# New instruction lists for every engine in a cross-attention and mixture-of-experts kernel, and a wait of GpSimd for the gates

## The chip, the cores and the metric

The kernel runs on one core of one Trainium2 chip. The metric is the device time of one execution in microseconds (us), the median of several runs. Five engines work side by side, each through its own list of instructions in order: TensorE (PE, matrix products and transpositions into PSUM), VectorE (DVE), ScalarE (ACT), GpSimd (POOL) and SyncE (SP, which here issues transfers). They meet only at semaphores.

## The reference

512 tokens of 128 values (two batches of 256) pass two stages:

```python
x = x + attention(layernorm(x), ctx, ctx)      # ctx: 512 rows per batch; scores times a scale per key, taken from 4 rows of the query
m = layernorm(x)
a = m + n1 + (n1 @ mix_w + mix_b)              # n1 = layer_norm(m, g1, be1)
n2 = layer_norm(a, g2, be2)
weights = top-2 of softmax(n2 @ router_w), over 8 experts
x = x + a + sum over e of weight[e] * (silu(n2 @ w1[e] + b1[e]) @ w2[e] + b2[e])
```

The hidden layer of an expert has 512 values. Everything is float32.

## The kernel before

Tokens stand in four tiles of 128 (i = 0 to 3, two to a batch b). The lists take them in the order 1, 0, 3, 2.

*Front.* Eight rows of x give the scale of each key. `scale_key(b, j)` multiplies a tile of 128 context rows by it on VectorE, ScalarE or GpSimd; TensorE turns the scaled tiles (`turn_key`) and the centred queries (`make_query`, `turn_query`); ScalarE copies the turned keys of a batch out of PSUM (`keys_turned`). `scores(i)` multiplies them. The query isn't divided by its deviation: VectorE's `row_max(i)` (L694) multiplies the scores by `rstd0`, which GpSimd makes as a power of -1/2 in `x_rstd(b)` (L341), and finds the extreme; `softmax(i)` on ScalarE takes the exponential. The probabilities are turned (`turn_probs`, `probs_turned`), `attend(i)` multiplies them by the context, `attended(i)` on VectorE makes x1. Both norms that follow are folded into one pair of roots (`rstd1_of`), a product with prepared mix weights (`prepare_mix`, `mix`) and `make_zb`, `make_x2`. `make_u2(i)` normalizes for the experts, `turn_u2` turns it, `n2_high(b)` and `n2_turned(b)` copy it out of PSUM.

The prepared mix weights need `mixw1` = mix_w plus one on the diagonal (`mix_and_one`, GpSimd), `scale_mix` (times g1) and the turned constants (`turn_constants`, `constants_turned`).

*Experts.* The products are made in three passes of a split float32: each value is a rounded high part and the low rest. `first_high(e)` and `second_high(e)` round the weights w1 and w2 of expert e on VectorE or ScalarE; `first_low(e)` (L365) and `second_low(e)` (L369) on GpSimd subtract and write the rest. A chunk n (0 to 31) is 128 of the hidden values of expert n // 4 for all 512 tokens. `hidden(n)` is three products of 128x512, `silu(n)` on ScalarE the activation, `high_part(n)` on ScalarE and `low_part(n)` on VectorE (L819) split it, and `project(n)` is three products with w2. The hidden layer of chunks 0 to 4 is done by halves (`early_high(n, b)`, `early_low(n, b)`), so that batch 0 can start ahead of batch 1. The last expert's second product goes another way (`project_last`).

Waits among the chunks: hidden(n) from 7 on writes a bank that an earlier chunk used and waits for its low_part (hidden(7) for 1, hidden(8) for 2, hidden(9) for 3, hidden(10) for 4, hidden(11) for 7 low parts). Project(n) waits for high_part(n) and low_part(n), project(4) for 5 low parts ahead of its first product.

*Router.* `logits(b)` on TensorE; on VectorE `route_top`, `route_largest`, `route_inverse`, `route_gates`, `route_match`, `route_weights`; on ScalarE `router_silu`. The weights are turned by TensorE (`turn_weights`, which also waits for six low parts, since it writes chunk 5's bank), copied (`route_turned`) and sent out and back by SP to be spread over the partitions. `weigh(e)` multiplies an expert's output by them, GpSimd adds the experts up.

*Residual.* `shifted(i)` (ScalarE or GpSimd) and `residual(i)` (GpSimd) make what is added at the end; `shift1_of(b)` on VectorE comes ahead of them.

The order of work is written out by hand as a list of calls at the end of each engine's block. Which engine makes an item and in which order is also told to the waits, by tables such as `kvs_made`: `made(kvs_made, (b, j))` gives the semaphore and the count to wait for. `keep_warm` issues products of ones that nobody reads. GpSimd's list before was:

```python
            scale_key(0, 2)
            mix_and_one()
            x_rstd(1)
            x_rstd(0)
            first_low(0)
```

## Time and profile before

| | |
|---|---|
| median of 3 runs | 73.37 us (73.31 to 73.42) |
| the profiled execution | 73.27 us, of which the span of the engines is 71.40 |
| TensorE busy | 66.7 us, 93% |
| VectorE, ScalarE, GpSimd busy | 53.7, 51.0, 38.9 us |

The span runs from the first instruction to the last; the profiled execution's own time holds 1.87 us more around it. The share of an engine is an average over stages of different kinds: the attention front, in which the engines hand small tiles to each other, and the experts.

### The profile page before, as it was taken

What the parts mean: (1) busy time and instruction counts of PE and PEld (TensorE: products, weight loads), DVE (VectorE), ACT (ScalarE), POOL (GpSimd) and SP (SyncE); (2) the same over time, 40 slices, a digit from 0 to 9 for tenths busy, and PEclk for the clock granted to TensorE, in tenths of its full rate; (3) what the DMA queues carried; (4) which work ended last, traced back from release to release, by engine and by line L of the source; (5) the groups of instructions that cost most, each with busy time, mean ns of one, the idle gap of its engine ahead of it and who ended that gap; (6) DMA issues with size and microseconds to landing.
All of it is one profiled execution on the core that took longest, in us unless ns stands there. A gap on an engine that the chain in (4) does not pass through costs nothing.

```text
span 71.4 us, 1232 instructions
## 1 busy us (share of the span) xinstructions
PE 66.7 (93%) x354; PEld 51.7 (72%) x354; DVE 53.7 (75%) x164; ACT 51.0 (71%) x107; POOL 38.9 (54%) x47
## 2 busy tenths in 40 slices
PE   5979999999789999999999999999999999999960
PEld 2156437999369998876777888888888887889950
DVE  2379399789998877999883998999894396605580
ACT  3447457999972399999999899988788878430000
POOL 5433733693943499991719996029939115680000
PEclk9999999999999999999999999999999999999999
DMA  0864799999950000000005897000000000000013
GB/s 2 259 191 130 191 338 313 319 333 335 335 170 19 0 0 0 0 0 0 0 9 180 315 261 258 22 0 0 5 0 0 0 0 0 0 9 5 0 39 108
DMA packets 9267, 7.41 MB, mean 104 GB/s; under 512 B 728, under 2 KB 7340, under 8 KB 9260
## 3 DMA queue, kind: packets, MB, share of 16 engines
q1 hardware_dynamic: 8444, 6.93, 31.9%
q10 hardware_dynamic: 816, 0.39, 1.9%
q8 instruction: 3, 0.05, 0.3%
q14 instruction: 4, 0.03, 0.1%
HBM read 7.04 MB, written 0.28 MB: 102 GB/s over the span
## 4 chain that ended last, share of the span: by engine, by line
PE 74%; ACT 9%; SPq 5%; POOL 3%; DMA 2%; issue 2%; DVE 1%; DVEq 0%
PE bank L1058 18%; PE bank L1059 18%; PE bank L1062 18%; PE bank L1101 5%; PE bank L968 4%; PE bank L1013 2%; DMA mixw<-in_L_ffn_mix_w_dram 2%; PE bank L1045 2%; POOL rstd L341 2%; PE bank L1051 2%; ACT L494 2%; PE bank L1046 2%; SPq L290 1%; ACT pT L457 1%; SPq L285 1%
## 5 line engine op out<-in xcount | busy, mean ns | idle before, releaser
L819 DVE TENSOR_TENSOR hidl<-bank,hidh 128x512 fp32r<-128x512 f32 x28 | 19.0, 686 | 5.4 <-ACT hidh L530 5.2
L523 ACT ACTIVATE bank<-bank,const_cols 128x512 f32<-128x512 f32 x28 | 18.6, 684 | 3.2 <-PE bank L1062 2.0
L530 ACT CAST hidh<-bank 128x512 fp32r<-128x512 f32 x27 | 16.2, 615 | 0.1
L365 POOL TENSOR_TENSOR w1l<-w1s,w1h 128x512 fp32r<-128x512 f32 x8 | 10.5, 1311 | 7.0 <-DVE w1h L619 4.9
L426 POOL TENSOR_TENSOR pT<-pT 128x512 f32<-128x512 f32 x5 | 6.5, 1305 | 9.6 <-DVE pT L830 9.4
L1058 PE MATMUL bank<-hidh,w2h 128*128 128x512 f32 x28 | 11.2, 399 | 0.1
L1059 PE MATMUL bank<-hidh,w2l 128*128 128x512 f32 x28 | 11.1, 396 | 0.0
L1062 PE MATMUL bank<-hidl,w2h 128*128 128x512 f32 x28 | 11.1, 396 | 0.0
L1058 PE MATMUL bank<-n2h,w1h 128*128 128x512 f32 x27 | 10.7, 395 | 0.0
L1059 PE MATMUL bank<-n2h,w1l 128*128 128x512 f32 x27 | 10.7, 395 | 0.0
L1062 PE MATMUL bank<-n2l,w1h 128*128 128x512 f32 x27 | 10.6, 392 | 0.0
L369 POOL TENSOR_TENSOR w2l<-w2s,w2h 128x512 fp32r<-128x512 f32 x7 | 9.2, 1324 | 1.9 <-ACT w2h L469 1.9
L830 DVE SCALAR_TENSOR_TENSOR pT<-bank,const_cols,weight_all 128x512 f32<-128x512 f32 x7 | 5.1, 744 | 3.1 <-PE bank L1062 3.1
L1058 PEld LDWEIGHTS bank<-hidh,w2h 128*128 128x128 f32 x28 | 5.3, 188 | 1.8 <-issue 0.6
L964 PE MATMUL bank<-const-bfloat16-1.0 128*128 128x128 bf16 (+1 forms) x22 | 5.8, 352 | 0.8 <-PEq L1239 0.8
L1062 PEld LDWEIGHTS bank<-hidl,w2h 128*128 128x128 f32 x28 | 5.3, 188 | 1.3
L1058 PEld LDWEIGHTS bank<-n2h,w1h 128*128 128x128 f32 x27 | 5.1, 188 | 1.5 <-DVE hidl L819 0.2
L1059 PEld LDWEIGHTS bank<-hidh,w2l 128*128 128x128 f32 x28 | 5.3, 188 | 1.2
L1062 PEld LDWEIGHTS bank<-n2l,w1h 128*128 128x128 f32 x27 | 5.1, 188 | 1.1
L1059 PEld LDWEIGHTS bank<-n2h,w1l 128*128 128x128 f32 x27 | 5.1, 188 | 1.0
L1013 PE MATMUL bank<-kv,pT 128*128 128x128 f32 x32 | 4.2, 278 | 0.0
L523 ACT ACTIVATE probs<-bank,const_cols 128x512 f32<-128x512 f32 x4 | 2.8, 688 | 1.9 <-PE bank L1062 1.9
(132 smaller groups left out, 124.7 us busy)
## 6 DMA issues: line engine op xcount, KB each, us to landing
w1s<-in_L_ffn_w_dram SPq DMA_DIRECT2D x8, 256.0 KB, 5.3
w2s<-in_L_ffn_w_dram SPq DMA_DIRECT2D x8, 256.0 KB, 5.5
weight_all<-weight_rows SPq DMA_DIRECT2D x7, 256.0 KB, 6.1
kv<-in_ctx_dram ACTq DMA_DIRECT2D x1, 256.0 KB, 2.9
xs<-in_x_dram SPq DMA_DIRECT2D x2, 128.0 KB, 3.1
kv<-in_ctx_dram SPq DMA_DIRECT2D x1, 256.0 KB, 3.6
out_dram<-result SPq DMA_DIRECT2D x2, 64.0 KB, 1.6
out_dram<-result ACTq DMA_DIRECT2D x2, 64.0 KB, 1.6
```

What stands on the lines that cost most here:

```text
L365: nc.gpsimd.tensor_tensor(w1l[:, e], w1s[:, e], w1h[:, e].bitcast(F32), ALU.subtract).then_inc(w1l_ready, 1)
L369: nc.gpsimd.tensor_tensor(w2l[:, e], w2s[:, e], w2h[:, e].bitcast(F32), ALU.subtract).then_inc(w2l_ready, 1)
L426: nc.gpsimd.tensor_tensor(acc, acc if e > 1 else y_part[:, 0], y_part[:, e % 2], ALU.add).then_inc(acc_ready, 1)
L523: nc.scalar.activation(activated(n), chunk_ps(n)[:], ACT.Silu, bias=const_cols[:, n:n + 1]).then_inc(hid_ready, 1)
L530: nc.scalar.copy(hidh[:, n % H_BUFS], activated(n)).then_inc(hidh_ready, 1)
L819: nc.vector.tensor_tensor(hidl[:, n % H_BUFS], activated(n), hidh[:, n % H_BUFS].bitcast(F32), ALU.subtract).then_inc(hidl_ready, 1)
L830: nc.vector.scalar_tensor_tensor(out=y_part[:, e % 2], in0=y_ps[e % Y_BANKS][:], scalar=const_cols[:, bias:bias + 1], in1=weight_all[:, e] ...
L964: nc.tensor.matmul(ps[:, 0:columns], ones[:, 0:P], ones[:, 0:columns], start=True, stop=True)
L1013: last = nc.tensor.matmul(attn_ps[i][:, 0:D], pT[:, i, j * P:(j + 1) * P], kv[:, i // TB, j], start=(j == 0), stop=(j == KC - 1))
L1058: nc.tensor.matmul(ps, high, moving_high, start=start, stop=False)
L1059: nc.tensor.matmul(ps, low, moving_high, start=False, stop=False)
L1062: return nc.tensor.matmul(ps, high, moving_low, start=False, stop=stop)
```

## The change

Every engine's list is put in a new order, and the tables of makers and of PSUM banks follow it. Some items change engine (scale_key, query_turned, probs_turned, shifted, scale_mix, second_high, first_high). One wait is new: GpSimd waits for `gate_ready`, which `route_gates` now signals, ahead of first_low(3). TensorE has one warm product more at the start, and fewer or other ones later. No operation's size changes, and the transfers stay as they are.

```diff
@@ -68,14 +68,14 @@
         bank = [stack.enter_context(nc.psum_tensor(f"bank{i}", [P, 512], F32)) for i in range(8)]
-        scale_ps, const_ps, prep_ps = bank[5], bank[7], bank[0]
-        kT_ps = [bank[0], bank[2]]
-        qT_ps = [bank[3], bank[4], bank[1], bank[4]]
-        score_ps = [bank[6], bank[5], bank[4], bank[0]]
-        pT_ps = [(bank[5], bank[2]), (bank[3], bank[7]), (bank[1], bank[2]), (bank[3], bank[5])]
-        attn_ps = [bank[6], bank[1], bank[7], bank[0]]
-        x1T_ps = [bank[4], bank[7], bank[1], bank[5]]
-        mix_ps = [bank[3], bank[6], bank[3], bank[6]]
+        scale_ps, const_ps, prep_ps = bank[5], bank[2], bank[3]
+        kT_ps = [bank[4], bank[7]]
+        qT_ps = [bank[0], bank[1], bank[0], bank[4]]
+        score_ps = [bank[1], bank[6], bank[4], bank[3]]
+        pT_ps = [(bank[7], bank[2]), (bank[5], bank[6]), (bank[4], bank[1]), (bank[7], bank[5])]
+        attn_ps = [bank[0], bank[1], bank[7], bank[6]]
+        x1T_ps = [bank[2], bank[6], bank[2], bank[5]]
+        mix_ps = [bank[3], bank[0], bank[6], bank[4]]
         n2T_ps = [bank[0], bank[4]]
         n2h_ps = [bank[0], bank[3]]
         logit_ps = bank[2]
@@ -218,19 +218,19 @@
         rstd2_made = [(rstd2_by_pool, [1, 0, 3, 2])]
         x1s_by_act = sem("x1s_by_act")
         x1s_by_pool = sem("x1s_by_pool")
-        x1s_made = [(x1s_by_act, [3, 1]), (x1s_by_pool, [2, 0])]
+        x1s_made = [(x1s_by_act, [3]), (x1s_by_pool, [0, 1, 2])]
         pT_tp_by_pe = sem("pT_tp_by_pe")
-        pT_tp_made = [(pT_tp_by_pe, [(1, 1), (1, 0), (0, 0), (0, 1), (3, 0), (3, 1), (2, 1), (2, 0)])]
+        pT_tp_made = [(pT_tp_by_pe, [(1, 0), (1, 1), (0, 0), (0, 1), (3, 1), (3, 0), (2, 0), (2, 1)])]
         kvs_by_dve = sem("kvs_by_dve")
         kvs_by_act = sem("kvs_by_act")
         kvs_by_pool = sem("kvs_by_pool")
-        kvs_made = [(kvs_by_dve, [(0, 1), (1, 2), (1, 3)]), (kvs_by_act, [(0, 0), (0, 3), (1, 0), (1, 1)]), (kvs_by_pool, [(0, 2)])]
+        kvs_made = [(kvs_by_dve, [(0, 1), (1, 3)]), (kvs_by_act, [(0, 0), (0, 2), (1, 0), (1, 2)]), (kvs_by_pool, [(0, 3), (1, 1)])]
         qT_by_dve = sem("qT_by_dve")
         qT_by_act = sem("qT_by_act")
-        qT_made = [(qT_by_dve, [0]), (qT_by_act, [1, 3, 2])]
+        qT_made = [(qT_by_dve, [1, 2]), (qT_by_act, [0, 3])]
         pT_by_dve = sem("pT_by_dve")
         pT_by_act = sem("pT_by_act")
-        pT_made = [(pT_by_dve, [(1, 0), (3, 0)]), (pT_by_act, [(1, 1), (0, 0), (0, 1), (3, 1), (2, 0), (2, 1)])]
+        pT_made = [(pT_by_dve, [(1, 0), (0, 0), (3, 1)]), (pT_by_act, [(1, 1), (0, 1), (3, 0), (2, 0), (2, 1)])]
         x1T_by_act = sem("x1T_by_act")
         x1T_made = [(x1T_by_act, [1, 0, 3, 2])]
         u2_by_dve = sem("u2_by_dve")
@@ -382,11 +383,12 @@
                 pool.wait_ge(*made(x1s_made, i))
                 nc.gpsimd.tensor_tensor(resid[:, i], x1s[:, i], x2[:, i], ALU.add).then_inc(resid_ready, 1)
-            scale_key(0, 2)
+            scale_key(0, 3)
+            scale_key(1, 1)
+            x_rstd(0)
+            x_rstd(1)
+            first_low(0)
             mix_and_one()
-            x_rstd(1)
-            x_rstd(0)
-            first_low(0)
             first_low(1)
             rstd1_of(1)
             mix_constant()
@@ -401,19 +403,22 @@
             pool.wait_ge(n2l_ready[1], 1)
             first_low(2)
             second_low(0)
+            shifted(0)
             second_low(1)
+            shifted(1)
+            shifted(2)
+            residual(0)
+
+            pool.wait_ge(gate_ready, 1)
+            first_low(3)
+            residual(1)
+            residual(2)
             second_low(2)
-            first_low(3)
-            shifted(2)
-            shifted(0)
-            residual(0)
-            first_low(4)
+            residual(3)
             pool.wait_ge(weight_ready, 1)
             second_low(3)
-            residual(1)
+            first_low(4)
             second_low(4)
-            residual(2)
-            residual(3)
             for e in range(1, E - 2):
                 if e + ACT_HIGH < E:
@@ -472,6 +477,11 @@
                 act.wait_ge(const_tp, 1)
                 nc.scalar.copy(const_cols[:], const_ps[:, 0:ROWS]).then_inc(const_ready, 1)
+            def scale_mix():
+                act.wait_ge(const_ready, 1)
+                act.wait_ge(mixw1_ready, 1)
+                nc.scalar.activation(mixwg[:], mixw1[:], ACT.Copy, scale=const_cols[:, G1]).then_inc(mixwg_ready, 1)
+
             def spread_be1():
                 act.wait_ge(const_ready, 1)
                 nc.scalar.activation(be1_wide[:], ident[:], ACT.Identity, bias=const_cols[:, BE1], scale=0.0).then_inc(be1_ready, 1)
@@ -531,64 +541,63 @@
             scale_turned()
             scale_key(0, 0)
-            scale_key(0, 3)
-            query_turned(1)
+            scale_key(0, 2)
+            keys_turned(0)
+            query_turned(0)
             scale_key(1, 0)
-            keys_turned(0)
-            scale_key(1, 1)
-            constants_turned()
+            scale_key(1, 2)
             query_turned(3)
             keys_turned(1)
-            query_turned(2)
+            constants_turned()
             softmax(1)
             softmax(0)
             probs_turned(1, 1)
-            probs_turned(0, 0)
+            softmax(3)
             probs_turned(0, 1)
-            softmax(3)
             spread_be1()
+            second_high(0)
+            scale_mix()
             softmax(2)
-            mix_weights()
             be1_through_mix()
             x1_turned(1)
-            probs_turned(3, 1)
+            mix_weights()
+            probs_turned(3, 0)
+            probs_turned(2, 0)
             x1_turned(0)
-            probs_turned(2, 0)
-            first_high(3)
             probs_turned(2, 1)
+            first_high(2)
             load_silu()
             x1_turned(3)
-            second_high(2)
+            second_high(1)
+            make_u2(1)
             x1_turned(2)
-            make_u2(1)
             n2_high(0)
             n2_turned(0)
-            first_high(2)
             n2_turned(1)
+            second_high(3)
+            first_high(3)
             silu(0)
             silu(1)
+            silu(2)
             high_part(1)
-            silu(2)
             silu(3)
             router_silu()
             high_part(2)
-            shifted(3)
+            high_part(3)
             silu(4)
-            high_part(3)
             high_part(4)
             silu(5)
+            shifted(3)
+            silu(6)
...
@@ -681,11 +690,6 @@
                 dve.wait_ge(*made(pT_tp_made, (i, half)))
                 nc.vector.tensor_copy(pT[:, i, half * 256:(half + 1) * 256], pT_ps[i][half][:, 0:256]).then_inc(pT_by_dve, 1)
-            def scale_mix():
-                dve.wait_ge(const_ready, 1)
-                dve.wait_ge(mixw1_ready, 1)
-                nc.vector.tensor_scalar(mixwg[:], mixw1[:], const_cols[:, G1], None, ALU.mult).then_inc(mixwg_ready, 1)
-
             def row_max(i):
                 dve.wait_ge(*made(score_made, i))
@@ -784,7 +788,7 @@
             def route_gates():
                 wait_step("above_rec")
-                named("gate", nc.vector.tensor_tensor(gate[:], silu_below[:], above_rec[:], ALU.mult))
+                nc.vector.tensor_tensor(gate[:], silu_below[:], above_rec[:], ALU.mult).then_inc(gate_ready, 1)
             def route_match():
                 wait_step("wanted")
@@ -793,6 +797,7 @@
             def route_weights():
                 settle()
+                dve.wait_ge(gate_ready, 1)
                 step(nc.vector.tensor_reduce(gate_sum[:], gate[:], AX_X, ALU.add))
                 step(nc.vector.scalar_tensor_tensor(out=picked[:], in0=below_rest[:, :, 0:E], scalar=0.0, in1=gate[:],
                                                     op0=ALU.is_equal, op1=ALU.mult))
@@ -843,43 +848,44 @@
                 nc.vector.scalar_tensor_tensor(out=resid[:, i], in0=b2_last[:], scalar=weight[:, i, E - 1:E],
                                                in1=resid[:, i], op0=ALU.mult, op1=ALU.add).then_inc(resid_b2_ready, 1)
+            x_stats(1)
+            scale_key(0, 1)
             x_stats(0)
-            scale_key(0, 1)
-            x_stats(1)
             x_aggregate(0)
             make_query(1)
+            make_query(0)
+            scale_key(1, 3)
+            query_turned(1)
+            x_stats(2)
             x_stats(3)
-            x_stats(2)
-            make_query(0)
-            scale_key(1, 2)
             x_aggregate(1)
             make_query(3)
-            scale_key(1, 3)
+            row_max(1)
             make_query(2)
-            query_turned(0)
-            row_max(1)
-            scale_mix()
             first_high(0)
             row_max(0)
+            query_turned(2)
+            recip_sum(1)
             row_max(3)
             probs_turned(1, 0)
-            recip_sum(1)
+            first_high(1)
+            probs_turned(0, 0)
+            row_max(2)
             recip_sum(0)
-            row_max(2)
-            first_high(1)
             attended(1)
+            recip_sum(3)
             x1_stats(1)
             aggregate1(1)
             attended(0)
+            x1_stats(0)
             recip_sum(2)
-            x1_stats(0)
-            probs_turned(3, 0)
             aggregate1(0)
+            probs_turned(3, 1)
             make_zb(1)
-            recip_sum(3)
             make_x2(1)
+            shift1_of(0)
+            x2_stats(1)
             make_zb(0)
-            x2_stats(1)
             attended(3)
             aggregate2(1)
             x1_stats(3)
@@ -903,27 +909,25 @@
             n2_low(0)
             make_u2(3)
             make_u2(2)
-            shift1_of(1)
-            shift1_of(0)
-            second_high(0)
             n2_high(1)
             n2_low(1)
-            second_high(1)
+            low_part(0)
             route_top()
-            low_part(0)
             low_part(1)
-            route_largest()
-            low_part(2)
             route_inverse()
             route_gates()
+            low_part(2)
+            shift1_of(1)
+            route_largest()
             low_part(3)
             route_match()
             low_part(4)
+            route_weights()
             low_part(5)
-            route_weights()
             first_high(4)
             low_part(6)
             route_turned()
+            second_high(2)
             low_part(7)
             low_part(8)
             second_high(4)
@@ -968,6 +972,7 @@
                 return nc.tensor.transpose(dst[:, n * P:(n + 1) * P], src, ident[:])
             keep_warm(WARM_START, bank[5])
+            keep_warm(1, bank[5], 2 * P)
             pe.wait_ge(ident_ready, 1)
             def turn_scale():
@@ -1110,105 +1115,103 @@
                                     ident[:]).then_inc(weightT_tp, 1)
             turn_scale()
-            keep_warm(6, bank[3], P)
+            keep_warm(5, bank[0], P)
             turn_key(0, 1)
-            keep_warm(1, bank[1], P)
+            keep_warm(1, bank[2], P)
             turn_key(0, 0)
-            keep_warm(1, bank[2], P)
+            keep_warm(1, bank[7], P)
             turn_key(0, 2)
+            keep_warm(1, bank[3], P)
+            turn_key(0, 3)
             keep_warm(1, bank[6], P)
             turn_query(1)
-            keep_warm(1, bank[7], P)
-            turn_key(0, 3)
             keep_warm(1, bank[5], P)
             turn_query(0)
-            keep_warm(1, bank[1], P)
+            keep_warm(1, bank[2], P)
+            turn_key(1, 3)
+            keep_warm(1, bank[3], P)
+            scores(1)
+            keep_warm(1, bank[5], P)
+            turn_key(1, 0)
+            turn_key(1, 1)
+            turn_constants()
+            turn_query(3)
             turn_key(1, 2)
-            keep_warm(1, bank[6], P)
-            turn_constants()
-            pe.wait_ge(*made(qT_made, 1))
-            turn_query(3)
-            turn_key(1, 0)
-            scores(1)
-            turn_key(1, 3)
-            turn_key(1, 1)
+            scores(0)
             turn_query(2)
-            scores(0)
             scores(3)
+            turn_probs(1, 0)
             turn_probs(1, 1)
-            turn_probs(1, 0)
             scores(2)
             turn_probs(0, 0)
             turn_probs(0, 1)
             attend(1)
             attend(0)
             prepare_mix()
-            turn_probs(3, 0)
             turn_x1(1)
             turn_probs(3, 1)
+            turn_probs(3, 0)
             turn_x1(0)
+            turn_probs(2, 0)
             turn_probs(2, 1)
-            turn_probs(2, 0)
             mix(1)
             attend(3)
             mix(0)
             attend(2)
             turn_x1(3)
-            keep_warm(1, bank[4])
+            mix(3)
             turn_x1(2)
-            mix(3)
-            keep_warm(1, bank[2])
+            keep_warm(1, bank[1])
             turn_u2(1)
             turn_u2(0)
             mix(2)
-            keep_warm(1, bank[4])
+            keep_warm(1, bank[3])
             early_high(0, 0)
             early_high(1, 0)
             early_high(2, 0)
             logits(0)
-            pe.wait_ge(*made(x2_made, 3))
-            early_high(3, 0)
-            turn_u2(3)
-            turn_u2(2)
-            early_high(4, 0)
             early_low(0, 0)
             early_low(1, 0)
             early_low(2, 0)
+            turn_u2(3)
+            turn_u2(2)
+            early_high(3, 0)
             early_low(3, 0)
+            early_high(4, 0)
             early_low(4, 0)
             early_high(0, 1)
-            logits(1)
-            early_low(0, 1)
             early_high(1, 1)
             early_high(2, 1)
+            early_low(0, 1)
             early_low(1, 1)
             early_high(3, 1)
+            early_high(4, 1)
             early_low(2, 1)
-            early_high(4, 1)
             early_low(3, 1)
+            logits(1)
             early_low(4, 1)
             hidden(5)
             hidden(6)
-            project(0)
             hidden(7)
             hidden(8)
+            project(0)
             project(1)
+            hidden(9)
             project(2)
-            hidden(9)
+            hidden(10)
             project(3)
             project(4)
+            turn_weights()
             project(5)
-            turn_weights()
-            hidden(10)
             hidden(11)
+            project(6)
             hidden(12)
-            project(6)
             project(7)
             hidden(13)
             project(8)
-            project(9)
             hidden(14)
             hidden(15)
+            project(9)
             for n in range(LISTED_HIDDEN, NCH):
                 hidden(n)
                 project(n - LAG)
```

## Rows read from the trace of the kernel before

**Rows 1.** The page: busy time of TensorE, and the clock granted in 40 slices.

```profile
PE 66.7 (93%) x354; PEld 51.7 (72%) x354; DVE 53.7 (75%) x164; ACT 51.0 (71%) x107; POOL 38.9 (54%) x47
...
PEclk9999999999999999999999999999999999999999
```

**Rows 2.** Busy time of TensorE in two windows, us, and granted clock.

```profile
25.90:34.10 8.20, 8.05 (x37) 1.00 0.00 0
34.10:64.80 30.70, 30.70 (x134) 1.00 0.19 62
```

**Rows 3.** The chain of waits, early: start us, us, what.

```profile
4.75 1.78 DMA mixw<-in_L_ffn_mix_w_dram
...
6.61 0.57 POOL mixw L361
7.18 1.36 POOL rstd L341 x2
```

**Rows 4.** VectorE's timeline, front: start us, us, engine, line, operation.

```profile
4.30 0.29 DVE L673 TENSOR_SCALAR kvs<-kv,scale_cols 128x128 f32<-128x128 f32 x1
...
6.77 0.49 DVE L667 TENSOR_SCALAR qn<-xs,meanvar 128x128 f32<-128x128 f32 x1
...
8.66 0.75 DVE L694 TENSOR_SCALAR_CACHE_REDUCE probs<-bank,rstd 128x512 f32<-128x512 f32 x1 [1.20 <-POOL rstd L341]
...
19.32 0.34 DVE L738 TENSOR_SCALAR qn<-x,meanvar,rstd 128x128 f32<-128x128 f32 x1
```

**Rows 5.** TensorE's timeline, at five places.

```profile
7.05 1.02 PE L992 MATMUL bank<-kTs,qT 128*128 128x512 f32 x2
...
12.11 1.95 PE L1013 MATMUL bank<-kv,pT 128*128 128x128 f32 x16
...
20.77 0.39 PE L1045 MATMUL bank<-n2h,w1h 128*128 128x256 f32 x1 [0.21 <-ACT n2h L508]
...
25.95 0.40 PE L1058 MATMUL bank<-n2h,w1h 128*128 128x512 f32 x1
...
32.53 0.47 PE L1058 MATMUL bank<-hidh,w2h 128*128 128x512 f32 x1
```

**Rows 6.** VectorE's timeline, middle.

```profile
25.41 0.69 DVE L813 CAST hidh<-bank 128x512 fp32r<-128x512 f32 x1 [0.43 <-ACT bank L523]
...
29.11 0.34 DVE L783 RECIPROCAL above_rec<-silu_above 128x32 f32<-128x32 f32 x1
29.49 1.17 DVE L787 TENSOR_TENSOR gate<-silu_below,above_rec 128x32 f32<-128x32 f32 x1
...
31.76 1.27 DVE L819 TENSOR_TENSOR hidl<-bank,hidh 128x512 fp32r<-128x512 f32 x2
32.95 0.17 DVE L796 TENSOR_REDUCE gate_sum<-gate 128x4 f32<-128x32 f32 x1
```

**Rows 7.** GpSimd's timeline, two operations.

```profile
4.36 0.70 POOL L356 TENSOR_SCALAR kvs<-kv,scale_cols 128x128 f32<-128x128 f32 x1 [1.01 <-ACT scale_cols L439]
...
29.31 1.30 POOL L365 TENSOR_TENSOR w1l<-w1s,w1h 128x512 fp32r<-128x512 f32 x1
```

**Rows 8.** SP's timeline and the landing of the context's two transfers.

```profile
2.14 0.47 SPq L286 DMA_DIRECT2D kv<-in_ctx_dram  x1
...
DMA to landing us min/median/max: 2.9/3.3/3.6
```

**Rows 9.** ScalarE's timeline, at four places.

```profile
6.22 0.57 ACT L453 COPY kTs<-bank 128x512 f32<-128x512 f32 x1
...
9.45 0.72 ACT L481 ACTIVATE probs<-probs,expbias 128x512 f32<-128x512 f32 x1 [0.36 <-DVE probs L694]
...
19.13 0.49 ACT L498 ACTIVATE qn<-x,shift,rstd 128x128 f32<-128x128 f32 x1
20.15 0.56 ACT L508 ACTIVATE n2h<-bank,const_cols 128x256 fp32r<-128x256 f32 x1 [0.53 <-PE bank L968]
```

**Rows 10.** TensorE's timeline, its first products.

```profile
0.76 2.72 PE L964 MATMUL bank<-const-bfloat16-1.0 128*128 128x512 bf16 x6 [0.76 <-PEq L1239]
```

More of the change, by code:

```diff
@@ L252, in xattn_moe_kernel @@
             sem(n) for n in ("resid_ready", "below_ready", "silu_ready", "weight_ready", "weightT_tp", "weightT_ready"))
+        gate_ready = sem("gate_ready")
         weights_out, spread_in, resid_b2_ready = (
@@ L574, in _ @@
             high_part(2)
-            shifted(3)
+            high_part(3)
             silu(4)
-            high_part(3)
             high_part(4)
             silu(5)
+            shifted(3)
+            silu(6)
             high_part(5)
-            silu(6)
+            high_part(6)
             silu(7)
-            high_part(6)
             high_part(7)
-            shifted(1)
             silu(8)
+            high_part(8)
             silu(9)
-            high_part(8)
             high_part(9)
             silu(10)
-            second_high(3)
             high_part(10)
```

## The prediction

> **What bounds the kernel now.** I read the page first. TensorE is busy 93% of the span and its granted clock is full in every slice [rows 1], so the next question is where its missing 7% lies. Cutting the span into windows answers it: from 34.10 to 64.80 us TensorE is busy for all 30.70 us, and from 25.90 to 34.10 for 8.05 of 8.20 [rows 2]. Behind 34 us nothing but TensorE counts: 44 chunks (hidden or project, three products each) run there, 30.70 / 44 = 0.70 us a chunk. So the end is the time at which TensorE gets into the hidden chunks plus fixed work plus what it waits among the early ones. An edit ahead of that moves the end one for one; an edit behind it on another engine moves nothing until TensorE waits for it.
>
> The chain of waits then shows what sets that start. Ahead of 9.4 us it isn't arithmetic: the copy of mix_w lands at 6.53, GpSimd adds one to it, and only then takes the two reciprocal roots of the first norm, which end at 8.54 [rows 3]. VectorE's timeline shows the same from the other side: its first row maximum starts at 8.66, after 1.20 us idle, released by GpSimd's root [rows 4]. The scores that it needs had begun at 7.05 and taken 1.02, so they were there at 8.07 [rows 5]. GpSimd's list holds a matter of the path (x_rstd) behind a matter that can wait (mix_and_one).
>
> There is one more wait, in the middle. Project(4) is the tenth chunk, counted from hidden(5), which starts at 25.95; nine chunks later is 25.95 + 9 x 0.697 = 32.22. It starts at 32.53 and takes 0.47 where a product's record is 0.40 [rows 5]: 0.38 us lost. It waits for low_part(4), the second of the pair that starts at 31.76, and VectorE is late there since its gate operation, 128x32 values, took 1.17 us from 29.49 [rows 6]. The sum over the same 128x32 values took 0.17 at 32.95 [rows 6], so the gate by itself is about 0.2. The gate ended when GpSimd's fourth first_low did, 29.31 + 1.30 = 30.61 [rows 7].
>
> **Change, the front (up to hidden(5)).** The two roots move ahead of mix_and_one and behind two key scalings. The second half of the context is issued at 2.14 and lands 3.6 later, at 5.74 [rows 8]. GpSimd's scaling of a key takes 0.70 [rows 7]: 5.78 to 6.5. The roots took 1.36 for two [rows 3], so the first is there at 7.2 and the second at 7.9, for 8.54 before. On the other side of row_max(1): all four keys of batch 0 are scaled by 5.06 (GpSimd's, 4.36 + 0.70 [rows 7]), turned by about 5.5, and copied by ScalarE in 0.57 [rows 9]: 6.15, for 6.79 before. TensorE has key(1,3) ahead of scores(1); VectorE scales it from 5.78 in 0.29 [rows 4] and it is turned by 6.3. Scores(1) thus runs 6.3 to 7.32 for 7.05 to 8.07, and row_max(1) starts at 7.4 for 8.66: 1.26 earlier.
>
> Not all of it reaches softmax(1). ScalarE's new list has keys_turned(1) and the constants ahead of it. Query(3) and key(1,2) are turned behind scores(1), by 7.95; the copy takes 0.57 and the next step starts 0.1 before its end, so about 8.46; constants to 8.62. Softmax(1) starts at 8.62 for 9.45 [rows 9]: 0.83 earlier. What is late next is ScalarE.
>
> From there I carried the new lists forward with the durations of the same operations. Scores(2) comes after both halves of probs(1), at 10.0; probs(0) is turned at 10.86, and attend(1) starts at 11.3 for 12.11 [rows 5]: 0.81. First_high(1), now ahead of row_max(2), costs VectorE about a third of a us, and row_max(2) has slack for it: it ends at 12.3, while softmax(2) starts at 12.9 only, behind second_high(0) and scale_mix on ScalarE, and its turned halves are wanted at 14.2. Mixwg is ready at 13.0 and TensorE wants it at 13.1: hidden, with 0.1 to spare. Bank numbers change, but each bank's former user is through, so they cost nothing. make_u2(0) on VectorE starts at 18.53 for 19.32 [rows 4]; make_u2(1) on ScalarE at 18.14 for 19.13 [rows 9], since it now goes ahead of x1_turned(2). Before, both ended together; now VectorE's is last. Its transposition is the only one left then, so n2_high(0) starts at 19.26 for 20.15 [rows 9], and the first early product at 19.86 for 20.77 [rows 5]. Second half: u2(2) is 0.78 earlier; TensorE waits about 0.1 twice; hidden(5) starts at 25.08 for 25.95. **Front: 0.87 us.** It could be 0.75 to 0.95.
>
> **Change, the middle.** TensorE now does hidden 5 to 8, then project 0 and 1, hidden 9, project 2, hidden 10, project 3 and 4, turn_weights, project 5. At 0.70 a chunk these are due at: hidden(9) 29.26, hidden(10) 30.65, project(4) 32.05, turn_weights 32.75, hidden(11) 33.55. On VectorE low_part(0) starts when silu(0) is done, at 24.52 for 25.41 [rows 6], now ahead of route_top. Then: top 25.85, low(1) 26.2, reciprocal 27.0 (0.34, rows 6), gate 27.4. GpSimd's second_low(1) runs until 27.9 and holds the gate until then; 0.5, not 1.0. Low(2) ends at 28.55, low(3) at 29.95, low(4) at 31.13, the weights at 32.0, low(5) at 32.6, low(6) at 33.5. Project(4) has 0.9 us to spare where it lacked 0.38. Turn_weights wants low(5) and the weights and has 0.15; hidden(11) wants low(6) and has 0.05. **Middle: the 0.38 goes**, and I give 0.05 back for the tight ones.
>
> The gate wait itself costs nothing in this order: GpSimd comes to it at 29.7, after shifted(2), and the gate is written at 27.9. If the gate were late, first_low(3), three residuals, second_low(2) and (3) and first_low(4) would stand behind it; who waits is hidden(12), due at 34.95 with first_low(3) done by 31.0, and project(8) and hidden(16), with about 1.5 us to spare. Weights reach the copy out about 1 us earlier, as TensorE does. SP's queue is unchanged. One small warm product more at the start ends before qrows are there; one of 512 columns less later on only fills waiting.
>
> **Sum.** 0.87 + 0.38 - 0.05 = 1.20 us. The profiled execution took 73.27 with a span of 71.40; its span would be 70.20 and its time 72.07. The median of three is 73.37, so I say 72.17.
>
> **Rivals.**
> First, *GpSimd gets the context first* (0.12). VectorE's key(1,3) and GpSimd's key(1,1) wait for the same landing at 5.74. A query scaling of VectorE took 0.49 instead of 0.29, from 6.77 to 7.26, while GpSimd's mix addition ran until 7.18 [rows 3, 4]: VectorE was held. Here it would be held for 0.7, scores(1) would start at 6.75, softmax(1) at 9.15: 72.17 + 0.5 = 72.7. Against it: when ScalarE's scale came, VectorE started at 4.30 and GpSimd at 4.36 [rows 4, 7]. The Trainium skill (SBUF — State Buffer, Who interferes with whom) says that issue order decides which of the two blocks, and that the loser blocks for the whole instruction; by that rule this rival is an all or nothing of 0.06 us, and the sum would be 72.17 or 72.7.
>
> Second, *the middle wait comes back at turn_weights or hidden(11)* (0.26). TensorE then waits where VectorE's list is tight. Each two-input operation of VectorE that falls under a GpSimd operation can cost up to 1 us, as the gate did (1.17 less 0.2); picked and weight fall beside residual(1), (2) and first_low(3). It gives 72.4 to 73.1.
>
> Third, *no change to be seen* (0.06): both of these together, 73.2 to 73.5.
>
> Fourth, *slower: TensorE's clock* (0.08). Between 17.0 and 19.9 TensorE waits for short stretches, and one warm product of 512 columns is taken from among them. The first six products of 512 columns took 2.72, or about 0.43 from one to the next, the pace of 1.2 GHz [rows 10]; among the chunks a product takes 0.23, that of 2.4. If the clock fell there, each product of 512 columns would cost 0.20 more, and from the seventh on (1.20 / 0.20 = 6) the kernel is slower than before: 73.6 to 75. Against it: the granted clock was full throughout [rows 1]. The Trainium skill (TensorE: Matmul & The Clock Gate, What's actually happening) has the throttled state as the default, released by activity; by that rule thinning the activity is a risk, which raises my chance from nil.
>
> **The numbers.** Forecast 72.17, its own range 71.9 to 72.4: 0.48. The four rivals have 0.12, 0.26, 0.06, 0.08. Range: low 71.9 (front at 0.95, no tight place costs, 72.04, less 0.1 for the runs' spread), high 73.0, which takes in the first rival and most of the second. A difference under 0.2% (0.15 us) can't be told from none. Faster 0.48 + 0.12 + 0.23 = 0.83; same 0.08; slower 0.09.
>
> **What would show it.** Row_max(1) near 7.4 without an idle stretch that ends on GpSimd's root; softmax(1) near 8.6; attend(1) 11.3; first early product 19.9; hidden(5) 25.1; gate operation under 0.7 us; no product among the chunks later than its due time; span 70.2. The prediction is wrong if key(1,3) is scaled after 6.4, if softmax(1) starts after 9, if TensorE shows gaps between 32 and 34, or if products of 512 columns take 0.43.

## The result and the profile after

The changed kernel takes 72.78 us (median of 22 runs) where the kernel before takes 73.34: a ratio of 0.992, 95% interval 0.990 to 0.994. It is 0.56 us faster; 1.20 was forecast, from 73.37 to 72.17, with a range of 71.9 to 73.0. The range holds the time and the direction is right, but the gain is less than half of the one forecast. Medians here and below are over all executions of a kernel; ratios and intervals leave out the few that take over 1.5% longer than its fastest, which come with every kernel. The span of the profiled execution is 70.8 for 71.4.

First, busy time of TensorE in the windows of [rows 2] (the last one ends 0.6 earlier): start and end, length, busy time (products), granted clock.

```profile
25.90:34.10 8.20, 8.20 (x38) 1.00 0.00 0
34.10:64.20 30.10, 30.10 (x131) 1.00 0.20 63
```

The middle has no gap left: 8.20 of 8.20, for 8.05 before. VectorE's timeline shows why. The gate operation, 1.17 us in [rows 6], takes 0.30, and GpSimd's second_low(1) runs beside it from 27.18 to 28.47:

```profile
25.33 0.69 DVE L818 CAST hidh<-bank 128x512 fp32r<-128x512 f32 x1 [1.34 <-ACT bank L533]
...
28.21 0.30 DVE L791 TENSOR_TENSOR gate<-silu_below,above_rec 128x32 f32<-128x32 f32 x1
...
31.99 0.68 DVE L824 TENSOR_TENSOR hidl<-bank,hidh 128x512 fp32r<-128x512 f32 x1
```

And the front? VectorE's and ScalarE's timelines at the first row maximum and the first softmax, for [rows 4] and [rows 9]:

```profile
6.04 0.29 DVE L682 TENSOR_SCALAR kvs<-kv,scale_cols 128x128 f32<-128x128 f32 x1 [0.37 <-DMA kv<-in_ctx_dram]
...
7.74 0.75 DVE L698 TENSOR_SCALAR_CACHE_REDUCE probs<-bank,rstd 128x512 f32<-128x512 f32 x1 [0.27 <-PE bank L997]
...
19.24 0.35 DVE L742 TENSOR_SCALAR qn<-x,meanvar,rstd 128x128 f32<-128x128 f32 x1
```

```profile
9.19 0.74 ACT L491 ACTIVATE probs<-probs,expbias 128x512 f32<-128x512 f32 x1
...
20.01 0.56 ACT L518 ACTIVATE n2h<-bank,const_cols 128x256 fp32r<-128x256 f32 x1 [0.56 <-PE bank L972]
```

Row_max(1) is 0.92 earlier, and it waits for TensorE now, not for GpSimd's root. Softmax(1) is only 0.26 earlier, and u2(0), which in [rows 4] starts at 19.32, only 0.08. TensorE's timeline holds the answer; these rows stand for the first, second, third and fourth of [rows 5]:

```profile
6.60 1.10 PE L997 MATMUL bank<-kTs,qT 128*128 128x512 f32 x2
...
7.59 0.39 PE L972 MATMUL bank<-ident,kvs 128*128 128x128 f32 x2
7.91 0.25 PE L992 MATMUL bank<-ident,const_rows 44*128 44x44 f32 x1
8.10 0.33 PE L972 MATMUL bank<-ident,qn 128*128 128x128 f32 x1
8.26 0.27 PE L972 MATMUL bank<-ident,kvs 128*128 128x128 f32 x1
8.37 1.02 PE L997 MATMUL bank<-kTs,qT 128*128 128x512 f32 x2
...
9.36 1.10 PE L997 MATMUL bank<-kTs,qT 128*128 128x512 f32 x2
...
12.03 1.95 PE L1018 MATMUL bank<-kv,pT 128*128 128x128 f32 x16
...
20.62 0.39 PE L1050 MATMUL bank<-n2h,w1h 128*128 128x256 f32 x1 [0.21 <-ACT n2h L518]
...
25.84 0.39 PE L1063 MATMUL bank<-n2h,w1h 128*128 128x512 f32 x1
```

From scores(1) at 6.60 to attend(1) at 12.03 TensorE goes from one operation to the next: it is busy for 5.43 of 5.43 us, where before it was for 4.90 of 5.06 (7.05 to 12.11). The chain of waits says it in one view (start, length, what):

```profile
2.15 3.79 DMA kv<-in_ctx_dram
...
6.04 0.30 DVE kvs L682
...
6.38 0.33 PE bank L972
...
6.76 0.94 PE bank L997 x2
...
7.98 0.19 PE bank L992
8.17 0.37 PE bank L972 x2
8.54 0.86 PE bank L997 x2
...
9.51 0.95 PE bank L997 x2
...
10.89 0.86 PE bank L997 x2
...
12.19 1.79 PE bank L1018 x16
```

Before, this chain ran over the landing of mix_w and GpSimd's roots [rows 3]. Now it starts at the landing of the second half of the context, 2.15 + 3.79 = 5.94, goes over one scaling on VectorE, and then stays on TensorE until 14.5. No row maximum and no softmax is on it. The first early product is 0.15 earlier than before (20.62 for 20.77), hidden(5) 0.11 (25.84 for 25.95). Differences of this size can't be read from single traces: in the first experiment below that leaves the front as it was, hidden(5) comes at 25.84 too. The larger part of the gain arises in the middle: the chunks stand in another order, but seven hidden and six project chunks lie ahead of the fourteenth in both, and it starts at 34.96 for 35.49, 0.53 earlier.

### The profile page after: what moved, and what is told of

Its sections match the earlier page's. It is cut to its first block, busy times and chain, and to the rows that moved or that the text cites. A ratio compares the mean times of both kernels' runs of the same rounds, so it can differ in the third digit from the quotient of the medians.

```text
span 70.8 us, 1233 instructions
## 1 busy us (share of the span) xinstructions
PE 66.5 (94%) x354; PEld 52.4 (74%) x354; DVE 52.6 (74%) x163; ACT 51.2 (72%) x106; POOL 39.8 (56%) x49
## 4 chain that ended last, share of the span: by engine, by line
PE 80%; ACT 8%; DMA 5%; SPq 2%; DVE 1%; issue 1%; DVEq 0%
PE bank L1064 18%; PE bank L1067 18%; PE bank L1063 18%; DMA kv<-in_ctx_dram 5%; PE bank L997 5%; PE bank L1106 5%; PE bank L972 5%; PE bank L1018 3%; PE bank L1050 2%; PE bank L1056 2%; ACT L504 2%; PE bank L1051 2%; ACT pT L462 1%; SPq L286 1%; PE bank L1042 1%; ACT n2h L518 1%
## 5 line engine op out<-in xcount | busy, mean ns | idle before, releaser
L968 PE MATMUL bank<-const-bfloat16-1.0 128*128 128x128 bf16 (+2 forms) x22 | 6.0, 378 | 0.8 <-PEq L1242 0.8
L968 PEld LDWEIGHTS bank<-const-bfloat16-1.0 128*128 128x128 bf16 x22 | 2.5, 129 | 2.4 <-issue 2.4
L997 PE MATMUL bank<-kTs,qT 128*128 128x512 f32 x8 | 4.2, 613 | 0.0
```

Of the source, the lines that this page charges most:

```text
L968: nc.tensor.matmul(ps[:, 0:columns], ones[:, 0:P], ones[:, 0:columns], start=True, stop=True)
L997: nc.tensor.matmul(score_ps[i][:], qT[:, i * P:(i + 1) * P], kTs[:, i // TB], start=True, stop=True).then_inc(score_by_pe, 1)
```

## The experiments

There were twelve runs, of ten kernels, in three groups; each is compared with the kernel before on its own chip, and its neighbours of the same group are the finer comparison. Medians of "before" in the groups: 73.36, 73.66, 73.56.

**The changed kernel again.** 

> The changed kernel once more, as the neighbour of the other runs. Theory A (the gain of the middle, 0.38 us, is whole, and of the front's 0.87 only about 0.1 is left, since TensorE's own work from the landing of the second context half up to attend(1) has no gap in it): ratio to before about 0.992, span near 70.8 to 71.0, attend(1) again at about 12.0. Theory B (the run that was profiled was a poor one, and the front gains 0.8 in most): attend(1) near 11.3 and 72.2 us.

Measured 72.68, ratio 0.991 (0.988 to 0.994), span 70.8, attend(1) at 11.97. So the execution that was profiled first was no exception.

**One part of the change on the kernel before: the gate wait.**

```diff
             second_low(2)
+            pool.wait_ge(gate_ready, 1)
             first_low(3)
```

(with the semaphore signalled by route_gates). 

> The kernel before with one part alone: GpSimd waits for the gates ahead of first_low(3). Theory A: the gate operation falls from 1.17 to some 0.2 to 0.3 us, low_part(4) comes about 0.9 earlier, project(4) no longer waits, and the whole is 0.38 us faster (ratio 0.995). Theory C (the wait for low_part(4) has another cause, or the lost time comes back at turn_weights or hidden(10)): no change, ratio 0.999 to 1.001.

Measured 72.91, ratio 0.995 (0.992 to 0.997): by the ratio 0.39 us, with 0.2 to 0.6 inside the interval. VectorE's and GpSimd's timelines:

```profile
29.38 0.19 DVE L789 TENSOR_TENSOR gate<-silu_below,above_rec 128x32 f32<-128x32 f32 x1
...
30.94 1.28 DVE L822 TENSOR_TENSOR hidl<-bank,hidh 128x512 fp32r<-128x512 f32 x2
```

```profile
29.65 1.30 POOL L366 TENSOR_TENSOR w1l<-w1s,w1h 128x512 fp32r<-128x512 f32 x1 [0.41 <-DVE gate L789]
```

The gate takes 0.19 where it took 1.17, and TensorE has project(4) at 32.11 without a pause. From hidden(5) to project(4) it is 6.27 (25.84 to 32.11) for 6.58 before, and project(4)'s record is back at 0.39 from 0.47: 0.39 together. The middle term is shown, both its size and its cause: an operation of VectorE with both inputs in SBUF stood behind a GpSimd operation that reads SBUF. GpSimd loses 0.4 us by waiting, and nobody waits for it.

**One part alone: the roots ahead of mix_and_one.**

```diff
             scale_key(0, 2)
-            mix_and_one()
-            x_rstd(1)
             x_rstd(0)
+            x_rstd(1)
+            mix_and_one()
```

> The kernel before with one part alone: GpSimd takes both roots of the first norm ahead of mix_and_one. VectorE's row_max(1) then starts near 8.1 instead of 8.66. Theory A (TensorE is full with scores(0) and scores(3) until 10.0 anyway): only the 0.16 us that it waited ahead of turn_probs(1) can go, attend(1) near 11.95, ratio 0.997 to 0.999. Theory B (the row maximum and softmax carry the front): 0.5 us faster, ratio 0.993.

Measured 73.05, ratio 0.998 (0.995 to 1.001): unclear by its interval, near what theory A says and away from 0.993. The execution that was profiled took 73.96 and had a slow front (last section), so attend(1) is read from the two runs with both parts, below.

**Issue the context's second half ahead of x's.**

```diff
+            sp.dma_start(kv[:, 1], kv_tok[1]).then_inc(kv_in[1], 16)
             sp.dma_start(xs[:, TB:2 * TB], x_tok[:, TB:2 * TB]).then_inc(x_in[1], 16)
-            sp.dma_start(kv[:, 1], kv_tok[1]).then_inc(kv_in[1], 16)
```

> The changed kernel with one exchange in SP's queue: the second half of the context is issued ahead of the second half of x. Theory A: the chain starts with that landing, so key(1,3) is scaled by about 5.6 instead of 6.04; then scores(1) is held by the copies of query 1 and of the keys of batch 0, and can start at about 6.45 instead of 6.60: 0.1 to 0.2 us faster than the changed kernel. Theory B: the landing is off the path, no change; or x's second half comes so late that query(3) holds TensorE, and it is slower.

Measured 72.81 beside 72.68 for the changed kernel: no gain to be seen, though six executions (72.41 to 72.86, and two of 74.50 and 74.91) can't tell 0.1 us. The profile is of the one of 74.91 and isn't read.

**Both parts on the kernel before**, all other lists as they were. 

> The kernel before with both parts alone: the gate wait of GpSimd and the roots ahead of mix_and_one, all other lists as they were. Theory A (the wait is worth 0.38 us, the roots only the short wait of TensorE ahead of turn_probs, 0.1 to 0.2): 0.5 us faster than before, ratio 0.992 to 0.994, as much as the whole change; the new lists around them add nothing. Theory D (the whole set of new lists is needed to keep what the front gives): like the gate wait alone, 0.995, or less.

Measured 72.63, ratio 0.987 (0.982 to 0.991), beside 72.84, 72.70 and 72.87 for the three variants of the changed kernel in its group. Repeated in the next group:

> The kernel before with only the gate wait and the roots moved, again, beside the changed kernel. Theory A: the same time as the changed kernel within 0.1 us, so the other moves of the change add nothing together. Rival: the first run of it was lucky, and it lies 0.2 us behind the changed kernel.

Measured 72.70, ratio 0.987 (0.981 to 0.993), and its neighbour:

> The changed kernel again, on the same chip as the three others. Span 70.8 to 71.1, about 0.6 us faster than before.

Measured 72.76, ratio 0.989 (0.984 to 0.994). So two small edits do what the whole set of new lists does. Their traces also show what the exchange of the roots is worth. From scores(0) to the first turned probabilities TensorE takes 1.76 in both (8.46 to 10.22, 8.41 to 10.17); before, it took 2.08 (8.24 to 10.32), and with the gate wait alone, whose front is the old one, 1.87 (8.33 to 10.20). The wait for the first softmax cost 0.1 to 0.3 us there, and it is gone.

**Put mix_and_one back ahead of the roots in the changed kernel.**

```diff
             scale_key(1, 1)
+            mix_and_one()
             x_rstd(0)
             x_rstd(1)
             first_low(0)
-            mix_and_one()
```

> The changed kernel with mix_and_one put back ahead of the two roots on GpSimd. The first root then ends near 8.0 instead of 7.5 and row_max(1) starts 0.3 to 0.5 later. Theory A (between the landing of the context and attend(1) TensorE has no gap, and softmax(1) waits behind the copy of the keys of batch 1 anyway): attend(1) stays near 12.0 and the time within 0.1 us of the changed kernel's. Theory B (the row maximum carries the front): 0.3 to 0.5 us slower than the changed kernel.

Measured 72.84, ratio 0.988 (0.983 to 0.994), among its neighbours (72.70, 72.87). VectorE does wait for the root again, and softmax(1) does not notice, since ScalarE's copies end later:

```profile
8.21 0.75 DVE L698 TENSOR_SCALAR_CACHE_REDUCE probs<-bank,rstd 128x512 f32<-128x512 f32 x1 [0.48 <-POOL rstd L342]
```

```profile
9.40 0.21 ACT L478 COPY const_cols<-bank 128x44 f32<-128x44 f32 x1
9.49 0.74 ACT L491 ACTIVATE probs<-probs,expbias 128x512 f32<-128x512 f32 x1
```

Softmax(1) is at 9.49 for 9.19 and attend(1) at 12.33 for 12.03, but that isn't the root's doing: scores(1) itself starts 0.31 later (6.91 for 6.60), since TensorE's pace rose late in this execution (last section). In all six traces read here that have the changed kernel's list on TensorE, it is 5.42 to 5.44 from scores(1) to attend(1), with scores(1) anywhere from 6.53 to 6.91.

**Take the constants out from ahead of scores(0).**

```diff
             turn_key(1, 1)
-            turn_constants()
...
             turn_probs(1, 1)
+            turn_constants()
             scores(2)
             turn_probs(0, 0)
+            pe.wait_ge(const_ready, 1)
```

(and the copy on ScalarE behind probs_turned(1, 1)). 

> The changed kernel with the turning of the constants moved from ahead of scores(0) to ahead of scores(2) on TensorE, and their copy on ScalarE from ahead of softmax(1) to behind probs_turned(1, 1). Scores(0), scores(3) and softmax(1) come about 0.2 us earlier. Theory A (TensorE's own work up to attend(1) is the path): what is saved ahead is spent behind, attend(1) near 12.0, time as the changed kernel's within 0.1 us. Theory B (softmax is the path): attend(1) and the end 0.2 us earlier.

Measured 72.70, ratio 0.989 (0.984 to 0.994). This is the sharpest of them. ScalarE's and TensorE's timelines:

```profile
8.57 0.73 ACT L491 ACTIVATE probs<-probs,expbias 128x512 f32<-128x512 f32 x1
```

```profile
6.40 1.10 PE L997 MATMUL bank<-kTs,qT 128*128 128x512 f32 x2
...
7.39 0.39 PE L972 MATMUL bank<-ident,kvs 128*128 128x128 f32 x2
7.62 0.27 PE L972 MATMUL bank<-ident,qn 128*128 128x128 f32 x1
7.73 0.27 PE L972 MATMUL bank<-ident,kvs 128*128 128x128 f32 x1
7.84 1.02 PE L997 MATMUL bank<-kTs,qT 128*128 128x512 f32 x2
...
10.29 0.26 PE L992 MATMUL bank<-ident,const_rows 44*128 44x44 f32 x1
...
11.88 1.95 PE L1018 MATMUL bank<-kv,pT 128*128 128x128 f32 x16
```

Softmax(1) starts at 8.57, where I had forecast it (8.62), 0.62 earlier than in the changed kernel; 0.20 of it is that scores(1) started earlier. Attend(1) is 0.15 earlier, less than those 0.20. From scores(1) to attend(1) it is 5.48 us, for 5.43: softmax isn't the path, TensorE is. The same rows give the price of turning the constants. From scores(1) to scores(0) it is 1.44 without them (6.40 to 7.84) and 1.77 with them (6.60 to 8.37): 0.33 us.

**Without the gate wait in the changed kernel.**

```diff
-            pool.wait_ge(gate_ready, 1)
             first_low(3)
```

> The changed kernel without GpSimd's wait for the gates. As predicted, in the new lists GpSimd comes to first_low(3) only after shifted(2) and residual(0), near 30.3, and the gates are written at 28.5: no change, ratio as the changed kernel's, 0.991. Rival: in some executions GpSimd gets ahead and holds the gates again: up to 0.4 us slower.

Measured 72.87, ratio 0.990 (0.985 to 0.994). GpSimd comes to first_low(3) at 30.36 and the gate starts at 28.28 and takes 0.32. The wait is inert in the new lists; it was of use in the old one. In the changed kernel it is the new order of GpSimd's list, which has first_low(3) 1.8 us behind the gate, that keeps the two apart.

**Issue the context's second half one transfer later.**

```diff
-            sp.dma_start(kv[:, 1], kv_tok[1]).then_inc(kv_in[1], 16)
             sp.dma_start(const_rows[0:NCH, :], b1.rearrange("e (c p) -> (e c) p", p=P)).then_inc(rows_in, 16)
+            sp.dma_start(kv[:, 1], kv_tok[1]).then_inc(kv_in[1], 16)
```

> The changed kernel with the second half of the context issued one transfer later on SP (behind the first rows of constants), some 0.5 us later. Theory A (the chain begins with that landing and TensorE has no gap from there to attend(1)): scores(1), attend(1) and the end move by 0.4 to 0.5 us, as much as the landing. Rival (later slack takes it up, or the transfers share the bandwidth so that it lands hardly later): under 0.2 us.

Measured 72.72, ratio 0.988 (0.982 to 0.994), beside 72.76: no change. Issued 0.52 later (2.67 for 2.15), the transfer took 0.5 less, landed at 5.97 for 5.94, and VectorE's key(1,3) starts at 6.02 for 6.04. So theory A's number is wrong here, and its reason isn't tested, since the landing didn't move; the rival named just that. The longest time to landing here, for 3.8 in the changed kernel:

```profile
DMA to landing us min/median/max: 3.0/3.1/3.3
```

**A version for the cause found.**

```diff
+            sp.dma_start(kv[:, 1], kv_tok[1]).then_inc(kv_in[1], 16)
             sp.dma_start(xs[:, TB:2 * TB], x_tok[:, TB:2 * TB]).then_inc(x_in[1], 16)
-            sp.dma_start(kv[:, 1], kv_tok[1]).then_inc(kv_in[1], 16)
...
             turn_key(1, 3)
-            keep_warm(1, bank[3], P)
+            turn_key(1, 1)
+            turn_constants()
             scores(1)
-            keep_warm(1, bank[5], P)
             turn_key(1, 0)
-            turn_key(1, 1)
-            turn_constants()
             turn_query(3)
```

> The changed kernel with two edits for the cause found: the second half of the context is issued ahead of the second half of x, and TensorE turns key(1, 1) and the constants ahead of scores(1), in the time in which it waits for the copies of the keys of batch 0, instead of behind it; two warm products fall away. Theory A: some 0.3 to 0.4 us less work behind the start of scores(1), which itself starts as before: attend(1) near 11.65, 0.3 us faster than the changed kernel, 72.4. Rival 1: the copied softmax becomes the path and only 0.1 is left. Rival 2: the constants haven't landed by 6.3, and TensorE waits for them.

Measured 72.46, ratio 0.985 (0.980 to 0.989), beside 72.76: 0.30 us faster than the changed kernel, as forecast, and the fastest of all; its six executions (72.29 to 72.52) lie below all six of its neighbour (72.57 to 72.94). TensorE's timeline:

```profile
5.94 0.69 PE L972 MATMUL bank<-ident,kvs 128*128 128x128 f32 x2
6.56 0.25 PE L992 MATMUL bank<-ident,const_rows 44*128 44x44 f32 x1
6.74 1.12 PE L997 MATMUL bank<-kTs,qT 128*128 128x512 f32 x2
...
8.03 1.02 PE L997 MATMUL bank<-kTs,qT 128*128 128x512 f32 x2
...
11.69 1.95 PE L1018 MATMUL bank<-kv,pT 128*128 128x128 f32 x16
```

Two small operations, key(1,1) and the constants, now run where TensorE had waited, ahead of scores(1). From scores(1) to attend(1) it is 4.95 for 5.43, still without a gap; scores(1) starts 0.14 later (6.74), and attend(1) is at 11.69 for 12.03. Those 0.34 come out at the end as 0.30. What the two warm products that fell away gave wasn't tried by itself.

## Why the prediction was wrong

**The middle: right.** Forecast 0.38 less 0.05, measured 0.39 as the gate wait alone and 0.42 from hidden(5) to the fourteenth chunk of the changed kernel (9.12 us for 9.54). The list of due times held too, counted from hidden(5): no product among the chunks waited. The claim that the wait itself costs and gives nothing in the new lists held, and so did the gate's length (under 0.7). One row was misread on the way: low_part(4) is the first of the pair that starts at 31.76, not the second. The first ends at 32.44, just ahead of project(4) at 32.53; the second ends at 33.03, after it. The term of 0.38 doesn't depend on it.

**The front: the step that failed** is "Softmax(1) starts at 8.62 for 9.45 ... What is late next is ScalarE", and with it "attend(1) starts at 11.3": 0.81 was forecast there, 0.08 came. Softmax(1) started at 9.19, later than the 9 that the prediction had named as a sign against itself. What is late next is TensorE, which has no gap from scores(1) to attend(1). Two terms were mis-sized.

Scores(1) was forecast for 6.3 and came at 6.60. The landing was taken as 5.74 from the row's 3.6 us and was 5.94; VectorE and TensorE took 0.1 more behind it. (VectorE's copy of query 1, which the prediction doesn't count, stands behind key(1,3) in its list and ends at 6.52.)

The larger one: from scores(1) to attend(1) I had 5.0 us and it took 5.43. All of it lies ahead of scores(2), which was forecast 3.7 behind scores(1) and came 4.13 behind it. Key(1,2) was to be turned 1.65 us after the start of scores(1) (7.95 less 6.3) and was so 1.93 after it (8.26 + 0.27 less 6.60): 0.28 of the 0.43. Turning the constants explains most of that: it costs TensorE 0.33, where a key or a query turned next to it costs 0.11 (7.62 to 7.73 to 7.84 in the run with the constants moved), although each of those waits for a semaphore of its own too. Without the constants key(1,2) was turned 1.60 after scores(1), near the 1.65 forecast with them. Moved behind the first probabilities, the constants cost at least as much there, so the whole stayed at 5.48. Of the other 0.15, 0.07 is in scores(3), which took 0.93 to its successor (9.36 to 10.29) where scores(0) took 0.86. Why turning the constants (44 rows) costs three times what a key does stays open.

That also explains why the roots gave so little. The new lists start scores(1) 0.45 earlier, with one turned tile of batch 1 ahead of it (key(1,3)) where four small operations had stood (key(1,2), constants, query(3), key(1,0)), and pay the difference back behind it: 5.43 us instead of 5.06. The wait of 0.1 to 0.3 for the first softmax, and what TensorE's list can be started earlier, is all that row_max's 1.26 us were worth.

**From attend(1) on: right.** To the first early product I had 8.56 us, it took 8.59 (before 8.66).

**The rivals.** The first (GpSimd gets the context first) didn't happen: VectorE started at 6.04, GpSimd at 6.10, in the order of the 0.06 us seen at 4.30. Nor is its price borne out: in the last version above GpSimd's scaling started first, at 5.53, and VectorE's at 5.58 took 0.28 all the same (one pair, 0.05 us apart). The second (a wait at turn_weights) didn't happen either. The times of both (72.7, and 72.4 to 73.1) would have fitted, and it was for them that the range reached up to 73.0: that it holds 72.78 is luck. The third and fourth didn't happen, though TensorE's low pace turned up elsewhere (below). The true case, a front whose gain ends at TensorE's own queue, had no rival of its own.

## What to carry to other kernels

A wait that is removed is worth what the engine behind it can start earlier, so add up the bound engine's own operations to the next fixed point before counting a softmax's or a root's lead; if its list has no gap there, only work taken out of it, or put into its idle time, counts. Price a small operation from a row of that same operation: the constants' turning cost 0.33 where its neighbours, turned in the same way, cost 0.11. And try the one or two edits that carry the argument alone: here a wait in one line and one exchange gave all that a new order of four lists gave.

## What the runs showed of the hardware

TensorE's early pace differs from one execution to the next, while the granted clock reads 1.00. A single turned tile takes 0.42 at the early pace, at which the first products of 512 columns come 0.43 apart as at 1.2 GHz [rows 10], and 0.28 to 0.33 at that of 2.4, at which those of the chunks come 0.23 apart. With the list of before on TensorE the change came before 4.7 (before, and the gate wait alone), at 5.3 and 5.6 (both parts) and near 9 (roots alone); with the changed kernel's list at about 5.0 (the profile above), 5.7 (the same kernel in the third group) and 6.6 (mix_and_one put back), and before 4.7 in the first repeat. In the run of the roots alone the span was 72.2:

```profile
6.69 0.42 PE L968 MATMUL bank<-ident,kvs 128*128 128x128 f32 x1
...
7.89 1.28 PE L992 MATMUL bank<-kTs,qT 128*128 128x512 f32 x2
9.01 0.38 PE L968 MATMUL bank<-ident,kvs 128*128 128x128 f32 x2
```

The Trainium skill (TensorE: Matmul & The Clock Gate, What's actually happening) has the slow state as the default that activity releases; these rows agree that TensorE starts slow and leaves that state during its work, at a time that differs. Where TensorE's own work is the path, as here, each such execution is longer: the one with the roots alone took 73.96 where the median is 73.05. Single profiles of a front must be compared from an event behind the change of pace, as from scores(1) here.

A GpSimd operation that reads SBUF can hold a VectorE operation with both inputs in SBUF until it ends: the gate took 1.17 us and ended 0.05 behind first_low(3) (30.66 and 30.61), and 0.19 with first_low(3) behind it. The Trainium skill (SBUF — State Buffer, Who interferes with whom) states that these two kinds contend and that issue order decides who waits, and these runs agree. It isn't so for every two-input operation: low_part takes one input from PSUM (the bank in its rows), and two of them took 1.29 from 26.14 in the trace of before, no more than elsewhere, under GpSimd's three second_low (25.56 to 29.36).
